# Orders within one period of a linear-attention and feed-forward block on eight cores: state sums ahead of a transpose, copies in two places, one norm earlier, another order at the end

## The chip, the cores and the metric

One Trainium2 chip, all eight cores. Each core computes two of the sixteen sequences, with its own copy of the weights, and the cores don't talk to each other. The metric is the device time of the slowest core, in microseconds (us); lower is better. Runs of one kernel are compared by their median.

## The reference, cut to what matters

Everything is in float32. A block of attention and a block of feed-forward, each behind a layer norm and each added to its input:

```python
x = x + attn(layernorm(x))         # x: 16 sequences, 1024 tokens, 256 features
x = x + ffn(layernorm(x))

def attn(x):                       # 16 heads of 16
    phi_q, phi_k = elu(x @ Wq.T) + 1, elu(x @ Wk.T) + 1
    # in chunks: state of all earlier chunks, and masked scores within the chunk
    inter = phi_q @ S_prefix;  z_inter = phi_q @ z_prefix
    scores = (phi_q @ phi_k.T) * causal_mask
    y = (inter + scores @ v) / max(z_inter + scores.sum(-1), 1e-6)
    return y @ Wo.T

def ffn(x):
    x_prev = x shifted by one token        # zero at the start of a sequence
    xr, xk = mu_r * x + (1 - mu_r) * x_prev, mu_k * x + (1 - mu_k) * x_prev
    return sigmoid(xr @ Wr.T) * (relu(xk @ Wk.T) ** 2 @ Wv.T)
```

## The kernel before

A core goes through its 2048 tokens in eight macro tiles of 256 tokens (`MACROS` = 8, `LAST` = 7), each of two tiles of 128 (`t` = 0, 1); a tile has four chunks of 32 tokens. Tile `n` is 2m + t. Each engine has its program written out by hand, and waits on semaphores; there is no scheduler. An engine does its instructions strictly in the order written, so a wait holds everything behind it.

What belongs to one macro tile i, and where it is done: VectorE takes statistics (`statistics1`) and normalises (`normal1`), GpSimd gives the reciprocal root (`rstd`). TensorE transposes (`turn_x`), ScalarE copies the rounded high part (`round_x`), VectorE the rest (`rest_x`), and all large products up to macro 5 are sums of three products of high and low parts. `queries`, `keys` and `values` follow. ScalarE takes relu and exp (`raw`), VectorE makes `phi_q` and `phi_k` (`feature_map`), and GpSimd spreads `phi_q` into `q_par` (`parity_q`). `turn_keys` brings `phi_k` back to token order for ScalarE's `k_par`. For each tile there are `scores` (32-row products), masked on VectorE (`mask_scores`, into `probs`), `state_products` (sums of a tile, copied by ScalarE's `copy_sums` and run up by GpSimd's `run_state`), and `attend`, which multiplies `probs` by `v_pair` in two halves (chunks 0 and 1, then 2 and 3) and `q_par` by the states. `normalise` on VectorE divides (`den`, `rden`, `yn`). `turn_y`, `round_y`, `rest_y`, `project_out` and `residual1` give `x2`. The second half has the same pattern: `statistics2`, `normal2`, `turn_x2`, then `keep_x2T` (ScalarE's copy of the transposes), `time_shift`, `mix` for `xk` and for `xr`, their high and low parts (`round_xk`, `rest_xk`, `round_xr`, `rest_xr`), `ffn_keys`, `ffn_gate`, `ffn_values`, `gate`, `residual`, and a store by SyncE.

The loop over i = 2 to 7 works on three macro tiles at once. TensorE's order in it: `queries(i)`, `attend(i-1,0)`, `keys(i)`, `ffn_keys(i-2)`, `attend(i-1,1)`, `values(i)`, `turn_y(i-1)`, `ffn_gate(i-2)`, `turn_keys(i)`, `project_out(i-1)`, `scores(i,0)`, `state_products(i,0)`, `turn_x(i+1)`, `ffn_values(i-2)`, `scores(i,1)`, `turn_x2(i-1)`, `state_products(i,1)`. For i = 2 `attend(1,1)` and `ffn_keys(0)` come ahead of `turn_y(1)`, and `values(2)` behind it.

ScalarE makes `v_pair` from the values in PSUM with sixteen small copies for a macro tile (`values_for_pairs`, line 522: four chunks, four slots each), which count up the semaphore `v_ready` together with four copies for the states: `COPIES` = 20 for a macro tile. Its order: the copies of chunk 0, `round_x(i+1)`, `copy_sums(2i)`, chunks 1 and 2, `keep_x2T(i-1)`, chunk 3, `round_xk(i-1)`. `attend(m,0)` waits for all twenty before its first product.

The last macro tile runs tile by tile behind the loop, with functions whose names end in `_last`, in ordinary float32 products; so do the feed-forward products of macro 6.

Of the kernel before, what the change touches and what calls it, by code (L numbers as in the profile page):

```python
# [34 lines left out]
SLOTS = P // (2 * DH)  # L35
CHUNKS = P // CHUNK
TILES = 2
# [7 lines left out]
def build(nc, x, w_q, w_k, w_v, w_o, f_r, f_k, f_v, mu_r, mu_k, out):  # L45
# [10 lines left out]
    with ctx:  # L56
# [18 lines left out]
        mu_r_sb = sb("mu_r_sb", [P, KB])  # L75
# [91 lines left out]
        def tokens(b):  # L167

            return b.rearrange("p (t n) -> p t n", t=TILES)
# [47 lines left out]
        pe_fk = sem("pe_fk")  # L217
# [230 lines left out]
        def _(act):  # L448
# [20 lines left out]
            def round_x(m):  # L469

                act.wait_ge(pe_xT, m + 1)
                if m >= 1:
                    act.wait_ge(pe_v, m)
                a.activation(xT_hi[:, :], ps_xT, ACT.Copy).then_inc(xT_hi_ready, 1)
# [39 lines left out]
                    rows = slice(0, (c + 1) * CHUNK)  # L514
                    a.activation(v_state[rows, m % 2, :, c, :, 0:DH], heads[rows], ACT.Copy).then_inc(v_ready, 1)  # L515

            def values_for_pairs(m, chunks):

                pairs = ps_v.rearrange("p t (b s r d) -> p (t b) s r d", s=SLOTS, r=2, d=DH)
                for c in chunks:  # L520
                    for slot in range(SLOTS):
                        a.activation(  # L522
                            v_pair[key_rows(slot, c), m % 2, c].rearrange(
                                "p t b r s w -> p (t b) r s w")[:, :, :, slot, 0:DH],
                            pairs[c * CHUNK:(c + 1) * CHUNK, :, slot], ACT.Copy).then_inc(v_ready, 1)
# [126 lines left out]
            for i in range(2, MACROS):  # L652
                if i >= 3:
                    copy_sums(TILES * i - 1)
                raw(i, ps_q, q_relu, q_exp, pe_q, phi_q_ready, q_raw_ready)
                if i == 2:
                    round_xk(0)
                raw(i, ps_k, k_relu, k_exp, pe_k, phi_k_ready, k_raw_ready)
                round_xr(i - 2)
                relu_keys(i - 2)  # L660
                square(i - 2)
                round_act(i - 2)
                round_y(i - 1)
                values_for_state(i)
                keys_by_token(i)
                half_sigmoid(i - 2)
                values_for_pairs(i, (0,))
                if i + 1 < MACROS:
                    round_x(i + 1)
                    copy_sums(TILES * i)  # L670
                    values_for_pairs(i, (1, 2))
                else:
                    copy_sums(TILES * i)
                    values_for_pairs(i, (1, 2, 3))
                keep_x2T(i - 1)
                if i < LAST:
                    values_for_pairs(i, (3,))
                if i <= SPLIT:
                    round_xk(i - 1)
            round_y_last(0)  # L680
# [5 lines left out]
                keep_x2T_last(t)  # L686
            for t in range(TILES):
                relu_square_last(t)
            for t in range(TILES):
                half_sigmoid_last(t)  # L690

        @block.vector
        def _(dve):
# [343 lines left out]
            for i in range(2, MACROS):  # L1037
                normalise(i - 1, 0)
                if i == 2:
                    rest_xk(0)  # L1040
                    f_low(1)
                mix(i - 2, mu_r_sb, xr, xr_hi_ready, xr_ready)
                feature_map(i, q_exp, q_relu, phi_q, q_raw_ready, (q_par_ready,), phi_q_ready)
                rest_xr(i - 2)
                normalise(i - 1, 1)
                if i + 1 < MACROS:
                    statistics1(i + 1)
                feature_map(i, k_exp, k_relu, phi_k, k_raw_ready, (pe_ktok,), phi_k_ready)
                rest_y(i - 1)
                if i + 1 < MACROS:  # L1050
                    normal1(i + 1)
                if i == 2:
                    f_high(2)
                    f_low(2)
                rest_act(i - 2)
                if i >= 3:
                    residual(i - 3)
                residual1(i - 1)
                statistics2(i - 1)
                mask_scores(i, 0)  # L1060
                if i + 1 < MACROS:
                    rest_x(i + 1)
                normal2(i - 1)
                mask_scores(i, 1)
                gate(i - 2)
                if i == LAST:
                    run_last_state()
                time_shift(i - 1)
                if i == LAST:
                    normalise(LAST, 0)  # L1070
                mix(i - 1, mu_k_sb, xk, xk_hi_ready, xk_ready)
                if i <= SPLIT:
                    rest_xk(i - 1)
# [6 lines left out]
            residual1_last(1)  # L1080
            normal2_last(0)
            normal2_last(1)
            for t in range(TILES):
                time_shift_last(t)
                mix_last(t, mu_k_sb, xk, pe_fk, xk_ready)
            gate(LAST - 1)
            for t in range(TILES):
                mix_last(t, mu_r_sb, xr, pe_r, xr_ready)
            residual(LAST - 1)
            for t in range(TILES):  # L1090
                gate_last(t)
# [2 lines left out]
        def _(pe):  # L1094
# [133 lines left out]
            def attend(m, t):  # L1228

                n = TILES * m + t  # L1230
                pe.wait_ge(probs_ready, n + 1)
                if t == 0:
                    pe.wait_ge(v_ready, COPIES * (m + 1))
                    if m >= 1:
                        pe.wait_ge(x2_ready, m)
                elif m < LAST:
                    pe.wait_ge(yn_ready, n)
                else:
                    pe.wait_ge(state_ready, n + 1)
                for half in range(2):  # L1240
                    for blk in range(KB):
                        for low in range(2):
                            for par in range(2):
                                c, g = 2 * half + low, half * PAIRS + SLOTS * blk
                                rows = slice((2 * low + par) * CHUNK, (2 * low + par + 1) * CHUNK)
                                mm(ps_y[n][rows, g:g + SLOTS], probs[:, t, c % 2, c // 2, blk, par],  # L1246
                                   v_pair[:, m % 2, c, t, blk, par],
                                   start=half == 0 and blk == 0, stop=False, skip_group_check=True)
                pe.wait_ge(state_ready, n + 1)
                for half in range(2):  # L1250
                    for blk in range(KB):
                        for low in range(2):
                            c, g = 2 * half + low, half * PAIRS + SLOTS * blk
                            if c == 0 and n % SEQ_TILES == 0:
                                continue
                            prefix = state[:, (n - 1) % STATES, blk, CHUNKS - 1] if c == 0 else \
                                state[:, n % STATES, blk, c - 1]
                            last = mm(ps_y[n][2 * low * CHUNK:2 * (low + 1) * CHUNK, g:g + SLOTS],  # L1258
                                      q_par[:, m % 2, blk, t * CHUNKS + c].rearrange("p r q -> p (r q)"),
                                      prefix, start=False, stop=True, skip_group_check=True)  # L1260
                last.then_inc(pe_y, 1)
# [170 lines left out]
            for i in range(2, MACROS):  # L1432
                queries(i)
                if i == 2:
                    turn_x2(0)
                attend(i - 1, 0)
                if i == 2:
                    pe.wait_ge(f_ready, 3)
                keys(i)
                if i == 2:  # L1440
                    attend(1, 1)
                    ffn_keys(0)
                    turn_y(1)
                    values(2)
                else:
                    ffn_keys(i - 2)
                    attend(i - 1, 1)
                    values(i)
                    turn_y(i - 1)
                ffn_gate(i - 2)  # L1450
                turn_keys(i)
                project_out(i - 1)
                scores(i, 0)
                state_products(i, 0)
                if i + 1 < MACROS:
                    turn_x(i + 1)
                ffn_values(i - 2)
                scores(i, 1)
                turn_x2(i - 1)
                state_products(i, 1)  # L1460
            attend(LAST, 0)
            attend(LAST, 1)
            turn_y_last(0)
# [3 lines left out]
            project_out_last(1)  # L1467
            ffn_gate(LAST - 1)
            turn_x2_last(0)
            turn_x2_last(1)  # L1470
            pe.wait_ge(act_k_ready, LAST)
            whole_by_token(tokens(bank_y[:, :]), f_t[:, FV - FR], act_k).then_inc(pe_fo, 1)
            for t in range(TILES):
                ffn_keys_last(t)
            for t in range(TILES):
                ffn_gate_last(t)
            for t in range(TILES):
                ffn_values_last(t)
# [25 lines left out]
```

## Time and profile before

| | before |
|---|---|
| median of 3 runs | 169.78 us (169.41 to 169.95) |
| the profiled execution | 169.68 us, span of its slowest core 168.0 us |
| spans of the eight cores | 166.7 to 168.0 us |
| granted clock of TensorE | 1.00 on all cores (0.999 on the slowest) |
| TensorE busy | 156.8 us, 93% |
| VectorE busy | 139.7 us, 83% |
| ScalarE busy | 118.8 us, 71% |
| GpSimd busy | 62.7 us, 37% |

The span is from the first to the last instruction of the slowest core; the profiled execution's own time holds what lies around it too. Products are pipelined on TensorE: in a timeline a group starts some 0.07 us before the modelled end of the one ahead of it, while the chain of waits puts them end to end. In rows PE is TensorE, DVE VectorE, ACT ScalarE, POOL GpSimd. All rows are of core 1.

### The profile page before, as it was taken

The page shows a single profiled execution, that of the slowest core. Times are in us where ns is not written, and L with a number is a line of the kernel's source. Part 1 is how long each engine was busy: PE and PEld are TensorE (multiplying, and loading weights), DVE is VectorE, ACT ScalarE, POOL GpSimd, SP SyncE. Part 2 cuts the span into 40 slices and gives each one's busy share as a digit, 9 for nine tenths or more (in the row PEclk, how much of TensorE's full clock was granted, in tenths as well). Part 3 has the DMA queues.
Part 4 walks back from the last instruction along what each step waited for, and adds up shares of the span by engine and source line. Part 5 has one row for each costly group of instructions (what it writes and reads, how often), then busy time and mean ns, then how long its engine had stood idle before and what let it go on. Part 6 is the DMA issues. An engine that isn't in the chain of part 4 may idle for free.

```text
span 168.0 us, 7412 instructions; the slowest of 8 cores (166.7 to 168.0 us)
## 1 busy us (share of the span) xinstructions
PE 156.8 (93%) x3140; PEld 141.7 (84%) x3140; DVE 139.7 (83%) x367; ACT 118.8 (71%) x300; POOL 62.7 (37%) x76
## 2 busy tenths in 40 slices
PE   5999999988799999999999999999999999989892
PEld 5998877776699899988998899889998899868691
DVE  5579979878997888988899789988898886899853
ACT  8655965776586876887787886888689779833350
POOL 5596266413241346053422245134605440400200
PEclk9999999999999999999999999999999999999999
DMA  4984000020000000230003000400010001101011
GB/s 130 197 239 124 4 4 4 6 66 0 4 0 4 4 6 0 67 68 4 0 6 125 8 0 0 129 6 4 4 62 6 4 0 41 29 4 64 0 66 62
DMA packets 6849, 6.51 MB, mean 39 GB/s; under 512 B 928, under 2 KB 6816, under 8 KB 6816
## 3 DMA queue, kind: packets, MB, share of 16 engines
q1 hardware_dynamic: 6816, 6.03, 12.5%
q8 instruction: 25, 0.41, 1.1%
q14 instruction: 8, 0.07, 0.2%
HBM read 3.93 MB, written 2.10 MB: 36 GB/s over the span
## 4 chain that ended last, share of the span: by engine, by line
PE 71%; DVE 11%; issue 10%; POOL 4%; ACT 3%; POOLq 1%; DVEq 0%
PE bank L1118 16%; PE bank L1127 14%; PE bank_scores L1222 6%; PE bank_kv L1201 5%; PE bank_y L1127 4%; PE bank_y L1246 4%; PE bank_y L1258 4%; PE bank_kv L1148 3%; PE bank L1157 2%; PE bank L1289 2%; PE bank L1185 2%; PE bank L1270 2%; DVE phi_k L805 1%; PE bank L1135 1%; POOL q_par L364 1%
## 5 line engine op out<-in xcount | busy, mean ns | idle before, releaser
L522 ACT ACTIVATE v_pair<-bank 32x128 f32<-32x128 f32 x120 | 32.8, 273 | 2.7
L357 POOL TENSOR_TENSOR rstd<-ve,minus_half 128x2 f32<-128x2 f32 x15 | 12.5, 832 | 37.3 <-DVE ve L777 37.2
L364 POOL TENSOR_TENSOR q_par<-phi_q,par_mask 128x1024 f32<-128x1024 f32 x8 | 15.5, 1942 | 18.0 <-DVE xr_lo L909 16.5
L515 ACT ACTIVATE v_state<-bank 32x512 f32<-32x512 f32 (+3 forms) x32 | 16.1, 577 | 2.8 <-PE bank L1127 2.8
L387 POOL TENSOR_TENSOR state<-kv_run,pair_mask 128x544 f32<-128x544 f32 x15 | 17.2, 1148 | 1.2
L383 POOL TENSOR_TENSOR kv_run<-kv_raw,kv_run 128x136 f32<-128x136 f32 x13 | 7.2, 556 | 26.1 <-PE bank_y L1258 11.5
L1118 PE MATMUL bank<-xT_hi,w_hi 128*128 128x256 f32 x64 | 14.4, 306 | 0.2 <-DVE xT_lo L797 0.2
L1222 PE MATMUL bank_scores<-q_par,phi_k 32*32 32x64 f32 x1024 | 13.9, 222 | 0.0
L1222 PEld LDWEIGHTS bank_scores<-q_par,phi_k 32*32 32x32 f32 x1024 | 11.2, 103 | 2.3 <-issue 0.3
L1246 PE MATMUL bank_y<-v_pair,probs 128*32 128x68 f32 x480 | 10.4, 225 | 2.5 <-issue 1.7
L1118 PE MATMUL bank<-xT_hi,w_lo 128*128 128x256 f32 x64 | 12.8, 280 | 0.0
L1118 PE MATMUL bank<-xT_lo,w_hi 128*128 128x256 f32 x64 | 12.7, 280 | 0.0
L815 DVE TENSOR_TENSOR probs<-bank_scores,causal 128x512 f32<-128x512 f32 x16 | 11.1, 691 | 1.7 <-PE bank_scores L1222 1.6
L1246 PEld LDWEIGHTS bank_y<-v_pair,probs 128*32 128x32 f32 x480 | 8.0, 109 | 4.9 <-issue 3.9
L1118 PEld LDWEIGHTS bank<-xT_hi,w_hi 128*128 128x128 f32 x64 | 9.7, 188 | 1.5 <-issue 0.3
L1201 PE MATMUL bank_kv<-v_state,k_par 128*32 128x68 f32 x512 | 10.9, 224 | 0.0
L1258 PE MATMUL bank_y<-state,q_par 128*64 128x68 f32 x232 | 10.4, 230 | 0.0
L1201 PEld LDWEIGHTS bank_kv<-v_state,k_par 128*32 128x32 f32 x512 | 8.2, 108 | 2.1 <-issue 1.2
L1118 PEld LDWEIGHTS bank<-xT_hi,w_lo 128*128 128x128 f32 x64 | 9.8, 188 | 0.0
L1118 PEld LDWEIGHTS bank<-xT_lo,w_hi 128*128 128x128 f32 x64 | 9.8, 188 | 0.0
L1258 PEld LDWEIGHTS bank_y<-state,q_par 128*64 128x64 f32 x232 | 8.3, 136 | 1.5
L532 ACT ACTIVATE yT_hi<-bank 128x512 fp32r<-128x512 f32 x7 | 4.2, 599 | 7.2 <-PE bank L1270 7.2
(195 smaller groups left out, 449.9 us busy)
## 6 DMA issues: line engine op xcount, KB each, us to landing
x_sb<-in_L_attn_x_dram SPq DMA_DIRECT2D x8, 256.0 KB, 4.7
out_dram<-out_sb SPq DMA_DIRECT2D x7, 256.0 KB, 2.5
w_nat<-in_L_attn_W_q_dram SPq DMA_DIRECT2D x1, 256.0 KB, 3.2
w_nat<-in_L_attn_W_k_dram SPq DMA_DIRECT2D x1, 256.0 KB, 5.8
w_nat<-in_L_attn_W_v_dram SPq DMA_DIRECT2D x1, 256.0 KB, 6.2
w_nat<-in_L_attn_W_o_dram SPq DMA_DIRECT2D x1, 256.0 KB, 6.8
w_nat<-in_L_ffn_W_r_dram SPq DMA_DIRECT2D x1, 256.0 KB, 7.4
w_nat<-in_L_ffn_W_k_dram SPq DMA_DIRECT2D x1, 256.0 KB, 8.4
```

The source lines that it names most:

```text
L357: g.tensor_tensor(out[:, :], ve[:, :], minus_half[:, :], ALU.pow).then_inc(signal, 1)
L364: g.tensor_tensor(q_par[:, m % 2].rearrange("p b g r q -> p (b g) r q"), phi_q[:, :, :].rearrange("p b (g q) -> p (b g) q", q=CHUNK).unsqu ...
L387: g.tensor_tensor(by_slot(n), wide(kv_run[:, n % 2]), slot_mask, ALU.mult).then_inc(state_ready, 1)
L515: a.activation(v_state[rows, m % 2, :, c, :, 0:DH], heads[rows], ACT.Copy).then_inc(v_ready, 1)
L522: a.activation(v_pair[key_rows(slot, c), m % 2, c].rearrange("p t b r s w -> p (t b) r s w")[:, :, :, slot, 0:DH], pairs[c * CHUNK:(c + 1) ...
L815: v.tensor_tensor(probs[:, t].rearrange("p l h b r q -> p l (h b r) q"), bank_scores[:, :, t * half:(t + 1) * half].rearrange("p l (g q) - ...
L1118: last = mm(ps[:, m], w[:, n, c, m * P:(m + 1) * P], o[:, c], start=j == 0, stop=j == len(parts) - 1)
L1127: last = mm(ps[:, t], o[:, c, t * P:(t + 1) * P], w[:, n, c], start=j == 0, stop=j == len(parts) - 1)
L1201: last = mm(ps_kv[32 * g:32 * g + 32, blk], k_par[:, m % 2, par, t, at:at + 32], heads[:, blk, g, par], start=blk == 0 and par == 0, stop= ...
L1222: last = mm(bank_scores[key_rows(slot, c), low, at:at + 2 * CHUNK], phi_k[rows, blk, first:first + CHUNK], q_par[rows, m % 2, blk, t * CHU ...
L1246: mm(ps_y[n][rows, g:g + SLOTS], probs[:, t, c % 2, c // 2, blk, par], v_pair[:, m % 2, c, t, blk, par], start=half == 0 and blk == 0, sto ...
L1258: last = mm(ps_y[n][2 * low * CHUNK:2 * (low + 1) * CHUNK, g:g + SLOTS], q_par[:, m % 2, blk, t * CHUNKS + c].rearrange("p r q -> p (r q)" ...
```

## The change

On TensorE, `state_products(i,1)` stands directly behind `scores(i,1)`, and `turn_x2(i-1)` behind it. `attend(m,0)` with m of 1 and above waits for all but the last eight copies before its first half, and for all before its second. On ScalarE two of the four copies of chunk 1 go ahead of `round_x(i+1)`, and two of chunk 3's ahead of `keep_x2T(i-1)`, in every iteration but the last. On VectorE, in iteration 2 alone, `normalise(1,1)` goes ahead of `rest_xr(0)`. At the end, VectorE's shift and mixes, TensorE's key and gate products and ScalarE's activations run tile by tile, and the feed-forward product of macro 6 goes ahead of the second tile's transposes.

```diff
-            def values_for_pairs(m, chunks):
+            def values_for_pairs(m, chunks, slots=range(SLOTS)):
...
-                    for slot in range(SLOTS):
+                    for slot in slots:
...
                 if i + 1 < MACROS:
+                    values_for_pairs(i, (1,), (0, 1))
                     round_x(i + 1)
                     copy_sums(TILES * i)
-                    values_for_pairs(i, (1, 2))
+                    values_for_pairs(i, (1,), (2, 3))
+                    values_for_pairs(i, (2,))
+                    values_for_pairs(i, (3,), (0, 1))
...
                 keep_x2T(i - 1)
                 if i < LAST:
-                    values_for_pairs(i, (3,))
+                    values_for_pairs(i, (3,), (2, 3))
...
                 relu_square_last(t)
-            for t in range(TILES):
                 half_sigmoid_last(t)
...
                 feature_map(i, q_exp, q_relu, phi_q, q_raw_ready, (q_par_ready,), phi_q_ready)
+                if i == 2:
+                    normalise(1, 1)
                 rest_xr(i - 2)
-                normalise(i - 1, 1)
+                if i > 2:
+                    normalise(i - 1, 1)
...
-            for t in range(TILES):
-                time_shift_last(t)
-                mix_last(t, mu_k_sb, xk, pe_fk, xk_ready)
+            time_shift_last(0)
+            mix_last(0, mu_k_sb, xk, pe_fk, xk_ready)
+            mix_last(0, mu_r_sb, xr, pe_r, xr_ready)
+            time_shift_last(1)
+            mix_last(1, mu_k_sb, xk, pe_fk, xk_ready)
             gate(LAST - 1)
-            for t in range(TILES):
-                mix_last(t, mu_r_sb, xr, pe_r, xr_ready)
+            mix_last(1, mu_r_sb, xr, pe_r, xr_ready)
...
                 if t == 0:
-                    pe.wait_ge(v_ready, COPIES * (m + 1))
+                    pe.wait_ge(v_ready, COPIES * (m + 1) - (2 * SLOTS if m >= 1 else 0))
...
                 for half in range(2):
+                    if t == 0 and half == 1 and m >= 1:
+                        pe.wait_ge(v_ready, COPIES * (m + 1))
...
                 scores(i, 1)
+                state_products(i, 1)
                 turn_x2(i - 1)
-                state_products(i, 1)
...
             turn_x2_last(0)
-            turn_x2_last(1)
             pe.wait_ge(act_k_ready, LAST)
             whole_by_token(tokens(bank_y[:, :]), f_t[:, FV - FR], act_k).then_inc(pe_fo, 1)
+            turn_x2_last(1)
             for t in range(TILES):
                 ffn_keys_last(t)
-            for t in range(TILES):
                 ffn_gate_last(t)
```

## Rows read from the trace of the kernel before

**Rows 1.** The page's head and its first part: busy us, share, instructions

```profile
span 168.0 us, 7412 instructions; the slowest of 8 cores (166.7 to 168.0 us)
...
PE 156.8 (93%) x3140; PEld 141.7 (84%) x3140; DVE 139.7 (83%) x367; ACT 118.8 (71%) x300; POOL 62.7 (37%) x76
```

**Rows 2.** Chain of waits, iterations 4, 5 and the end: start, length, what

```profile
89.69 1.42 PE bank L1127 x12
...
91.89 0.59 PE bank L1289 x4
92.48 0.61 PE bank_kv L1201 x32
93.09 1.61 PE bank L1118 x12
94.70 0.20 issue
...
109.25 0.78 PE bank_scores L1222 x53
...
157.83 1.73 PE bank_y L1142 x8
```

**Rows 3.** Timeline of ScalarE, iteration 4: start, length, operation, idle before and releaser

```profile
89.72 0.60 ACT L474 ACTIVATE xT_hi<-bank 128x512 fp32r<-128x512 f32 x1 [0.70 <-PE bank L1157]
...
90.52 2.36 ACT L522 ACTIVATE v_pair<-bank 32x128 f32<-32x128 f32 x8
92.91 0.60 ACT L540 ACTIVATE x2T<-bank 128x512 f32<-128x512 f32 x1
...
93.62 1.18 ACT L522 ACTIVATE v_pair<-bank 32x128 f32<-32x128 f32 x4
```

**Rows 4.** Timeline of VectorE, iterations 4 and 5

```profile
93.63 0.69 DVE L881 TENSOR_TENSOR shift<-x2T 128x512 f32<-128x512 f32 x1 [0.41 <-ACT x2T L544]
...
99.51 0.69 DVE L909 TENSOR_TENSOR xr_lo<-xr,xr_hi 128x512 fp32r<-128x512 f32 x1
100.55 0.17 DVE L837 TENSOR_SCALAR den<-bank_y 128x16 f32<-128x16 f32 x1 [0.34 <-PE bank_y L1258]
...
103.23 0.69 DVE L850 TENSOR_TENSOR yT_lo<-bank,yT_hi 128x512 fp32r<-128x512 f32 x1
```

**Rows 5.** Timeline of GpSimd, iteration 5

```profile
100.29 1.89 POOL L364 TENSOR_TENSOR q_par<-phi_q,par_mask 128x1024 f32<-128x1024 f32 x1 [2.15 <-DVE xr_lo L909]
```

**Rows 6.** Timeline of TensorE, iteration 5, first product of `project_out`

```profile
104.18 0.48 PE L1127 MATMUL bank_y<-w_hi,yT_hi 128*128 128x256 f32 x2
```

**Rows 7.** Timelines of GpSimd and VectorE, iteration 7

```profile
136.54 1.89 POOL L364 TENSOR_TENSOR q_par<-phi_q,par_mask 128x1024 f32<-128x1024 f32 x1 [2.15 <-DVE xr_lo L909]
...
137.64 1.34 DVE L805 SCALAR_TENSOR_TENSOR phi_k<-k_exp,k_relu 128x512 f32<-128x512 f32 x1
```

**Rows 8.** Timelines of VectorE and TensorE, iteration 2

```profile
43.70 0.68 DVE L805 SCALAR_TENSOR_TENSOR phi_q<-q_exp,q_relu 128x512 f32<-128x512 f32 x1
44.48 0.69 DVE L909 TENSOR_TENSOR xr_lo<-xr,xr_hi 128x512 fp32r<-128x512 f32 x1
45.09 0.17 DVE L837 TENSOR_SCALAR den<-bank_y 128x16 f32<-128x16 f32 x1
...
53.34 0.69 DVE L815 TENSOR_TENSOR probs<-bank_scores,causal 128x512 f32<-128x512 f32 x1
...
46.06 0.66 PE L1270 MATMUL bank<-ident,yn 128*128 128x128 f32 x4 [1.20 <-DVE yn L843]
...
54.77 0.88 PE L1222 MATMUL bank_scores<-q_par,phi_k 32*32 32x64 f32 x64
```

**Rows 9.** Timelines of TensorE and VectorE, the last macro tile

```profile
157.39 0.44 PE L1358 MATMUL bank_scores<-ident,xn 128*128 128x128 f32 x2 [0.42 <-DVE xn L965]
...
158.97 0.61 DVE L982 SCALAR_TENSOR_TENSOR xk<-shift,mu_k_sb,x2T 128x128 f32<-128x128 f32 x2
```

**Rows 10.** Timeline of TensorE, start of `attend` of macro 7

```profile
147.52 0.68 PE L1246 MATMUL bank_y<-v_pair,probs 128*32 128x68 f32 x32 [0.42 <-issue]
```

## The prediction, made before any run of the changed kernel

> **What bounds the kernel now.** I read first the page's busy shares: the execution spans 168.0 us and TensorE is busy 156.8 us of it [rows 1]. So a gain has to come from the 11 us in which TensorE waits, or from TensorE doing the same products in less time. Next I read the chain of waits. From 55 us to 134 us it runs through TensorE alone, in periods of 18.14 us (one macro tile each), and leaves it once a period: 0.20 us ahead of `attend` that no releaser is named for [rows 2]. The timeline of ScalarE names it: the last four `v_pair` copies end at 93.62 + 1.18 = 94.80, and `attend` starts at 94.90 [rows 3]. Third, the timeline of VectorE in the same period, for what comes close behind: it waits 0.41 for `x2T`, 0.34 for the second half of `attend`, and is otherwise full; its `yT_lo` ends at 103.23 + 0.69 = 103.92, and `project_out`, which needs it, starts at 104.18 [rows 4, 6]. That is 0.26 us of slack, the smallest margin that I found behind TensorE. Outside the periods TensorE stands still in the opening (1.20 us ahead of `turn_y(1)`, released by `yn`, [rows 8]) and at the end (0.42 us ahead of the second tile's `turn_x2`, [rows 9]). Each edit aims at one of these places.
>
> **TensorE's period.** Before: scores 0.78, `turn_x2` 0.59, state sums 0.61, queries 1.61, wait 0.20 [rows 2]. The same twelve products of a projection take 1.42 where they come straight behind a transpose, as `ffn_values` does behind `turn_x` [rows 2]; behind the narrow state products they take 1.61. With the state sums directly behind the scores and the transposes between them and the queries, the queries pay 1.42 and the transposes still 0.59 (they follow narrow products either way). That saves 0.19. The wait goes too: the first half of `attend` then needs chunks 0 and 1 alone, copied long before, and for the second half the remaining copies are due as follows. Two of chunk 1's copies (1.18 / 4 = 0.295 each) move ahead of `round_x`; ScalarE idles 0.70 there [rows 3], so 0.59 is covered, and if that idle time were gone `round_x` and all behind it would be up to 0.59 late. Eight copies follow as before and end at 92.88. `keep_x2T` now finds its transposes ending 0.61 later, at 93.10, and starts at about 93.13 instead of 92.91: 0.22 late. Then only two copies stand behind it: done at 93.13 + 0.71 + 0.59 = 94.43, before the second half of `attend` wants them (94.51 + 0.31). So TensorE alone gains 0.39 by the chain; by starts in the timeline (a product issues some 0.07 before its forerunner's modelled end where it need not wait) 0.45. The extra wait inside `attend` holds nothing when it is met already.
>
> **What is late next.** `time_shift` goes with `x2T`: 0.22 late relative to the scores. From there VectorE runs shift, key mix, `xk_lo`, first norm, receptance mix, `phi_q`, `xr_lo`, second norm, statistics, `phi_k`, `yT_lo`. These 9.60 us (93.63 to 103.23) hold one pause that the change removes: 0.34 as idle time, or 100.55 - (99.51 + 0.61) = 0.43 by starts, where 0.61 is the step from `xr_lo` to a norm that needn't wait (44.48 to 45.09, [rows 8]). So `yT_lo` ends at 93.85 + 9.60 - 0.43 + 0.69 = 103.71, with the 0.06 to TensorE 103.77; TensorE would start `project_out` at 104.18 - 0.45 = 103.73. The two are nearly level. Back to the next scores it is 5.00 us on TensorE whatever comes, so the period is 17.73 with the pause at 0.43, 17.82 with 0.34, and 17.69 by TensorE alone: a gain of 0.41, 0.32 or 0.45. I take 0.37, the middle of the two that VectorE's rows give. There are four such periods (scores of macro 2 to scores of macro 6). In the fifth VectorE has no statistics and no normalising of a next macro tile, so TensorE's 0.45 holds: 4 x 0.37 + 0.45 = 1.93.
>
> GpSimd is where this could be dearer. In the last period `phi_k` took 1.34 instead of 0.69 because `q_par` ran beside it: `phi_k` began at 137.64, `q_par` ended at 138.43, `phi_k` at 138.98 [rows 7]. In the other periods `phi_k` arrived after `q_par` had ended (100.29 + 1.89 = 102.18, [rows 5]). Without the pause it arrives 2.59 after `xr_lo` starts, and `q_par` ends 2.67 after: an overlap of 0.08. In the row `phi_k` ended 0.55 after `q_par`, less than its own 0.69, so 0.08 of overlap costs nothing by the row. The Trainium skill, SBUF — State Buffer, section Who interferes with whom, says that a VectorE instruction with two SBUF inputs and a GpSimd instruction that reads SBUF exclude each other, and the later one blocks until the first has ended. By that rule `phi_k` would run its whole 0.69 after `q_par`, 0.08 later each period, and the time would come out at about 167.0; the row's 0.55 shows that part of the work is done by then.
>
> **The opening.** In iteration 2 the second norm moves ahead of `xr_lo`. It can start 0.61 behind `phi_q`, at 43.70 + 0.61 = 44.31 instead of 45.09 [rows 8], so `turn_y(1)` starts 0.78 earlier, at 45.28, and not sooner than its forerunner allows (1.20 of idle time before it). `xr_lo` then starts at about 45.14 instead of 44.48, 0.66 late; `ffn_gate(0)` needs it only at 47.2. `q_par(2)` is 0.65 late too, holds `phi_k(2)` as in rows 7 to about 48.35, and `turn_keys(2)` wants that at 48.63. Behind them VectorE itself gains only about 0.14 (its work is the same, and `residual1(1)` no longer waits). So the mask of `scores(2,0)`, done at 53.34 + 0.69 - 0.14 = 53.89, is due at 54.77 - 0.77 = 54.00: just met. I count 0.77. It can lie between 0 (VectorE 0.8 late on that way) and 0.78.
>
> **The end.** In the last period the 0.42 wait ahead of `attend(7,0)` [rows 10] goes for the first half. I cost it at nothing: the norm behind it stands in VectorE's queue behind `time_shift(6)`, which decides. After that the sequence is unchanged up to `turn_x2_last`. There the FFN product of macro 6 goes ahead of the second tile's transposes, whose 0.42 wait falls away [rows 9]. In its place the second tile is late: transposes end at about 158.97 instead of 157.83, and `xk` of it came 1.75 after that before (158.97 + 0.61 - 157.83), so it is there at 160.5 to 160.7; TensorE fills the time with the first tile's keys and gate and arrives at 160.55. Then VectorE has `gate(6)` and two mixes (some 1.2 us) before the second tile's gate product, TensorE 0.9 of keys: a new wait of 0.1 to 0.3. I take 0.35 as the gain here, between 0.1 and 0.46.
>
> Sum: 0.77 + 1.93 + 0.35 = 3.05. The profiled execution took 169.68 us, 0.10 below the median of 169.78, so 166.63 becomes 166.7 on the scale of the median.
>
> **The rivals.**
> A. The opening gives nothing: `q_par(2)` and the reciprocal root of macro 3 behind it on GpSimd are 0.65 late, VectorE's normalising with them, and the mask of `scores(2,0)` comes no earlier than TensorE was there before. For it: the margin is 0.1 us. Against: the rows leave that margin. 169.78 - 2.28 = 167.5.
> B. The change doesn't take the wait away: ScalarE is some 0.4 later than I reckon, and TensorE waits for the last copies at the second half instead. Then a period gains 0.19 or so, five 0.95, the whole 2.07: 167.7. For it: `keep_x2T`, with the new wait for its transposes, still stands ahead of the last two copies. Against: 0.39 us of margin.
> C. VectorE becomes the bound by GpSimd's hold on it. If `phi_k` is held as in rows 7, each of the four periods is 0.65 longer than 17.73, that is 0.24 longer than now; 0.77 + 0.45 + 0.35 = 1.57 less 0.96 leaves 0.61: 169.2.
> D. Slower: the same hold, longer. From 0.80 us a period on (4 x 0.39 = 1.57) it eats everything; the whole `q_par`, 1.89, is its end; at 1.0 us the time is 0.8 above, 170.6. For it: VectorE runs gapless beside GpSimd from `xr_lo` on. Against: `q_par` starts 0.09 after `xr_lo` and so ends about when `phi_k` arrives; it would have to start 0.7 later.
>
> **How the numbers follow.** The forecast, every step within its bounds (166.0 to 167.2), 0.60; A 0.14; B 0.12; C 0.08; D 0.06. All of the gains at their upper ends make 0.78 + 5 x 0.45 + 0.46 = 3.49, 166.3; with the scatter of the runs (169.41 to 169.95) 165.9 is the low end. The high end, 168.2, takes in A and B and parts of both together, and leaves out C and D. Within 0.3% (0.5 us, about what a measurement tells from no change) come half of C's neighbourhood and a part of D: 0.06; slower 0.06; faster 0.88.
>
> **What would show it.** Queries of 1.42 in the chain and no idle time ahead of `attend`; periods of 17.7 to 17.8 between the scores; `shift` 2.7 to 2.8 us behind the start of the second scores (2.59 before); no idle time on VectorE ahead of the second `den`; either TensorE waiting some 0.1 for `yT_lo`, or no wait. `turn_y(1)` near 45.3, scores of macro 2's second tile near 54.0. At the end no wait ahead of the second `turn_x2`, a short one ahead of the last gate product. A `phi_k` over 1 us in the middle periods, or TensorE waiting for `v_pair` in mid-`attend`, would make it wrong; so would a mask of macro 2 that TensorE waits for.

## The result, and the profile after

The changed kernel takes 167.97 us (median of 4 runs, 167.56 to 168.12) against 169.69 beside it: a ratio of 0.9895, 95% interval 0.9871 to 0.992. Timed again later it came to 0.9896, interval 0.9876 to 0.9916. That is 1.72 us faster. The forecast was 3.05 faster, 166.7: sign and range hold, the size does not. One later run of the kernel with `xr_hi` in halves (182.78 us) and one of the kernel before (185.64 us) showed a lower granted clock on four cores, 0.83 to 0.95, and are left out of the ratios.

The rows of a run are those of its slowest core; for the changed kernel this is core 2. The page's head and first part, to be read against [rows 1]:

```profile
span 166.1 us, 7412 instructions; the slowest of 8 cores (165.1 to 166.1 us)
...
PE 156.3 (94%) x3140; PEld 141.5 (85%) x3140; DVE 139.7 (84%) x367; ACT 119.0 (72%) x300; POOL 62.6 (38%) x76
```

The span is 1.9 shorter and TensorE's busy time only 0.5: the rest is waiting that went. The chain of waits in iterations 4 and 5 (start, length, what), which answers [rows 2]:

```profile
90.19 0.79 PE bank_scores L1228 x53
90.98 0.61 PE bank_kv L1207 x32
91.59 0.60 PE bank L1297 x4
...
92.94 0.70 DVE shift L883
...
95.24 0.69 DVE xk_lo L903
...
96.68 1.45 DVE xr L894 x2
...
98.18 0.51 issue
98.69 0.59 ACT relu_k L550
99.28 0.04 issue
99.32 1.70 PE bank L1133 x12
...
108.16 0.79 PE bank_scores L1228 x53
```

Before, this chain ran through TensorE alone. Now it leaves TensorE behind `turn_x2` and goes by way of `x2T`, `shift`, the two mixes and `xr` to ScalarE's `relu_k`, and comes back at the product of line 1133. The period, from the second tile's scores of one macro tile to those of the next, is 108.16 - 90.19 = 17.97; it was 18.14. The eight cores agree on it: the first four periods took 18.10 to 18.15 before, and take 17.95 to 18.03 now. TensorE's timeline in the same iteration names the place:

```profile
90.12 0.85 PE L1228 MATMUL bank_scores<-q_par,phi_k 32*32 32x64 f32 x64
...
93.53 0.68 PE L1254 MATMUL bank_y<-v_pair,probs 128*32 128x68 f32 x32
94.14 0.69 PE L1266 MATMUL bank_y<-state,q_par 128*64 128x68 f32 x12
...
98.39 0.69 PE L1266 MATMUL bank_y<-state,q_par 128*64 128x68 f32 x16
99.32 0.50 PE L1133 MATMUL bank<-w_hi,xT_hi 128*128 128x256 f32 x2 [0.23 <-ACT relu_k L550]
...
103.09 0.48 PE L1133 MATMUL bank_y<-w_hi,yT_hi 128*128 128x256 f32 x2
```

`attend` starts at 93.53 with no idle time ahead of it, as forecast. But `values(i)` now waits 0.23 for `relu_k`, and the same 0.23 stands there in all five periods. `values` needs nothing that `relu_k` computes: the two products `ps_v` and `ps_fk` lie in the same PSUM bank, so `values` may not write until ScalarE has read the FFN keys of the macro tile before. ScalarE's timeline, against [rows 3] (idle before and releaser in brackets):

```profile
92.21 0.60 ACT L540 ACTIVATE x2T<-bank 128x512 f32<-128x512 f32 x1 [0.24 <-PE bank L1297]
...
92.93 0.58 ACT L522 ACTIVATE v_pair<-bank 32x128 f32<-32x128 f32 x2
...
98.16 0.63 ACT L571 ACTIVATE xr_hi<-xr 128x512 fp32r<-128x512 f32 x1 [0.59 <-DVE xr L894]
98.69 0.58 ACT L550 ACTIVATE relu_k<-bank 128x512 f32<-128x512 f32 x1
```

ScalarE stands idle 0.59 before `xr_hi`, waiting for VectorE's `xr`; `relu_k`, whose own input has been there since 97.85, stands behind it in the queue. VectorE's timeline, against [rows 4]:

```profile
92.94 0.69 DVE L883 TENSOR_TENSOR shift<-x2T 128x512 f32<-128x512 f32 x1 [0.63 <-ACT x2T L544]
...
96.68 1.44 DVE L894 SCALAR_TENSOR_TENSOR xr<-shift,mu_r_sb,x2T 128x256 f32<-128x256 f32 x2
...
99.43 0.17 DVE L839 TENSOR_SCALAR den<-bank_y 128x16 f32<-128x16 f32 x1
...
101.32 0.19 DVE L779 TENSOR_SCALAR ve<-mv 128x2 f32<-128x2 f32 x1
101.42 0.68 DVE L807 SCALAR_TENSOR_TENSOR phi_k<-k_exp,k_relu 128x512 f32<-128x512 f32 x1
102.13 0.69 DVE L852 TENSOR_TENSOR yT_lo<-bank,yT_hi 128x512 fp32r<-128x512 f32 x1
```

Where the time went, by starts on TensorE's timeline of the slowest core (`scores(2,1)` are the scores of macro tile 2's second tile):

| stretch | before | after | gain | forecast |
|---|---|---|---|---|
| first `turn_x2` to `scores(2,1)` | 17.12 | 16.43 | 0.69 | 0.77 |
| `scores(2,1)` to `scores(6,1)`, four periods | 72.52 | 71.88 | 0.64 | 1.48 |
| to `scores(7,1)`, the fifth | 17.76 | 17.58 | 0.18 | 0.45 |
| to `ffn_keys(6)` | 5.59 | 5.49 | 0.10 | 0 |
| to the last product | 13.13 | 12.81 | 0.32 | 0.35 |

The gains make 1.93; the first stretch starts 0.10 later, so the last product comes 1.83 earlier. Both ends came nearly as worked out. What is missing is 1.11 us in the five periods.

### The profile page after: what moved, and what is told of

Read it like the earlier page. It is cut to its first block, busy times and chain, and to the rows that moved or that the text cites. A ratio compares the mean times of both kernels' runs of the same rounds, so it can differ in the third digit from the quotient of the medians.

```text
span 166.1 us, 7412 instructions; the slowest of 8 cores (165.1 to 166.1 us)
## 1 busy us (share of the span) xinstructions
PE 156.3 (94%) x3140; PEld 141.5 (85%) x3140; DVE 139.7 (84%) x367; ACT 119.0 (72%) x300; POOL 62.6 (38%) x76
## 4 chain that ended last, share of the span: by engine, by line
PE 54%; DVE 21%; issue 14%; ACT 6%; POOL 3%; DVEq 0%; POOLq 0%
PE bank L1133 15%; PE bank_scores L1228 6%; DVE xr L894 5%; PE bank_kv L1207 5%; PE bank_y L1133 4%; PE bank_kv L1154 3%; DVE shift L883 3%; PE bank L1124 3%; DVE xk L894 3%; PE bank L1163 2%; PE bank L1297 2%; DVE xk_lo L903 2%; PE bank L1191 2%; ACT xk_hi L578 2%; PE bank L1278 2%
## 5 line engine op out<-in xcount | busy, mean ns | idle before, releaser
L894 DVE SCALAR_TENSOR_TENSOR xr<-shift,mu_r_sb,x2T 128x256 f32<-128x256 f32 x14 | 9.0, 679 | 0.0
```

The source lines that it names most:

```text
L894: v.scalar_tensor_tensor(out=out[:, c], in0=shift[:, c], scalar=mu[:, c:c + 1], in1=x2T[:, m % 2, c, 0:MACRO], op0=ALU.mult, op1=ALU.add). ...
```

## The experiments

The theory (T1): the period is now set by the loop scores, `turn_x2`, `x2T`, `shift`, `xr`, `xr_hi`, `relu_k`, `values`, and the order "state sums ahead of `turn_x2`" feeds it, since it puts `x2T` 0.22 later behind the scores. The rival: the same loss comes from elsewhere on VectorE, above all from `yT_lo`, as the prediction had it.

**Undoing the TensorE order alone, in the changed kernel** (and, below, making it alone in the kernel before):

```diff
                 scores(i, 1)
-                state_products(i, 1)
                 turn_x2(i - 1)
+                state_products(i, 1)
```

> The changed kernel with one part undone: on TensorE turn_x2(i-1) stands between scores(i,1) and state_products(i,1) again; copies, two-step wait, opening and end stay changed. Theory 1 (what bounds the changed kernel is a loop over ScalarE: scores, turn_x2, x2T, shift, xr, xr_hi, relu_k, and values(i), which wait for relu_k since both use one PSUM bank; putting turn_x2 later lengthened it): x2T comes 0.22 us sooner after the scores, relu_k too, the 0.23 us wait ahead of values goes, the queries cost 1.61 again. Period 17.87 us instead of 17.97, about 0.4 to 0.5 us less in all: 167.5 us, 0.987 of before. Theory 2 (as the prediction reckoned: the swap saves 0.19 a period on TensorE and costs nothing that binds; the rest is lost elsewhere): 0.19 more a period, about 168.9 us, 0.995 of before.

Measured: 167.54 us, ratio 0.9864 (0.9847 to 0.9881). The chain's period is 108.24 - 90.41 = 17.83, and no wait stands ahead of `values`. The chain between these scores runs through TensorE alone. So the order that was to gain 0.19 a period on TensorE costs 0.14 a period here. The first full period (macro 2 to macro 3) is the exception: it takes 18.16 against 17.98 in the changed kernel, as `turn_x2` there waits for the `xn` of VectorE's `normal2`. TensorE's timeline of this run, iteration 2:

```profile
55.44 0.66 PE L1297 MATMUL bank<-ident,xn 128*128 128x128 f32 x4 [0.23 <-DVE xn L876]
```

> The kernel before with one edit only: state_products(i,1) ahead of turn_x2(i-1) on TensorE; copies, the single wait, opening and end as before. Theory 1: x2T is 0.22 us later after the scores, and the four copies of chunk 3 behind it too; attend waits for all of them, so the period grows by about 0.2 us although the queries cost 0.19 less: 18.35 us, about 1.0 us slower, 170.7 us, 1.006 of before. Theory 2 (the swap saves 0.19 a period by itself): 168.8 us, 0.995.

Measured: 170.62 us, ratio 1.0051 (1.0036 to 1.0065): slower than before. Its period is 109.99 - 91.67 = 18.32. TensorE's timeline of that run, iteration 4:

```profile
95.68 0.68 PE L1246 MATMUL bank_y<-v_pair,probs 128*32 128x68 f32 x32 [0.59 <-issue]
```

The wait for the `v_pair` copies, 0.20 in [rows 2], became 0.59: the queries are 0.18 shorter, and the last copies, behind a later `keep_x2T`, come later after the scores (they end at 94.41 + 1.17 = 95.58, 3.98 behind the start of the scores at 91.60; it was 94.80 - 91.04 = 3.76). Without the new place of the copies, the order loses 0.18 a period.

**`relu_k` ahead of `xr_hi`** on ScalarE (from the third iteration on), so that it no longer stands behind VectorE:

```diff
-                round_xr(i - 2)
-                relu_keys(i - 2)
+                if i >= 3:
+                    relu_keys(i - 2)
+                    round_xr(i - 2)
+                else: ...
```

> The changed kernel, with relu_keys(i-2) ahead of round_xr(i-2) on ScalarE from iteration 3 on. Theory 1: relu_k starts when the keys' products end, some 0.8 us sooner, and the wait ahead of values goes; but xr_hi starts about 0.25 us later behind it, xr_lo, the second norm and yT_lo with it, and TensorE then waits for yT_lo ahead of project_out instead: the period stays within 0.1 us of 17.97, 168.0 us, 0.989 to 0.991 of before. Rival (the wait ahead of values is all that stands in the way): 0.30 a period less, five periods, 166.5 us, 0.981. Rival 2 (the wait only names the last of several that end together): the wait stays.

Measured: 167.3 us, ratio 0.9856 (0.9838 to 0.9874); period 108.15 - 90.27 = 17.88, a gain of 0.09. More than T1 gave it, far less than the 0.30 of a kernel where only `relu_k` is late. VectorE's timeline of this run:

```profile
99.12 0.69 DVE L915 TENSOR_TENSOR xr_lo<-xr,xr_hi 128x512 fp32r<-128x512 f32 x1 [0.32 <-ACT xr_hi L571]
...
100.22 0.42 DVE L849 TENSOR_TENSOR yn<-bank_y,rden 128x256 f32<-128x256 f32 x1
...
102.32 0.68 DVE L856 TENSOR_TENSOR yT_lo<-bank,yT_hi 128x512 fp32r<-128x512 f32 x1
```

and TensorE's:

```profile
100.70 0.66 PE L1282 MATMUL bank<-ident,yn 128*128 128x128 f32 x4
...
103.06 0.50 PE L1137 MATMUL bank_y<-w_hi,yT_hi 128*128 128x256 f32 x2
```

`values` is no longer held. But `xr_hi` is now later, and `xr_lo` waits 0.32 for it; behind it the second norm's `yn` ends at 100.64, just ahead of `turn_y` (100.70), and `yT_lo` at 103.00, just ahead of `project_out` (103.06), the place that the prediction had named. In the chain `turn_y` takes 0.57 instead of 0.44 and `project_out` 1.51 instead of 1.42, 0.22 together. Two paths lead through `xr`; freeing the first in this way lengthens the second, which takes back most of the gain.

**`xr_hi` in two halves**, each begun when its half of `xr` is there; this shortens both paths:

```diff
-                act.wait_ge(xr_ready, KB * (m + 1))
...
-                a.activation(xr_hi[:, :], xr[:, :], ACT.Copy).then_inc(xr_hi_ready, 1)
+                for c in range(KB):
+                    act.wait_ge(xr_ready, KB * m + 1 + c)
+                    a.activation(xr_hi[:, c], xr[:, c], ACT.Copy).then_inc(xr_hi_ready, 1)
```

> The changed kernel, with ScalarE's copy xr_hi in two halves, the first of which starts when the first of VectorE's two receptance mixes is done (the first ends 0.45 us before the second). Theory 1: both loops that run through xr_hi (relu_k to values, and xr_lo to yT_lo) shorten by about 0.2 us, the period goes from 17.97 to about 17.75: five periods, 1.0 us less, 166.9 us, 0.983 of before. Theory 2 (the bound is TensorE or VectorE elsewhere): no change, or slower by the 0.13 us that two halves cost more than one copy, 168.0 to 168.5 us, 0.990 to 0.993.

Measured: 166.80 us (median of 166.59, 166.62, 166.98 and 167.01), ratio 0.9825 (0.9807 to 0.9843); period 107.68 - 89.93 = 17.75. ScalarE's timeline, then TensorE's:

```profile
97.55 0.75 ACT L572 ACTIVATE xr_hi<-xr 128x256 fp32r<-128x256 f32 x2 [0.25 <-DVE xr L895]
98.21 0.58 ACT L550 ACTIVATE relu_k<-bank 128x512 f32<-128x512 f32 x1
```

```profile
98.13 0.69 PE L1267 MATMUL bank_y<-state,q_par 128*64 128x68 f32 x16
98.84 0.51 PE L1134 MATMUL bank<-w_hi,xT_hi 128*128 128x256 f32 x2
```

`relu_k` ends at 98.79, `values` starts at 98.84, and the trace puts no idle time ahead of it. By starts 0.08 of the hold is left (98.84 instead of 98.13 + 0.63 = 98.76; the step from that group to `values` is 0.63 before the change). One rounding cut in two, which begins earlier and ends earlier, gives back 0.22 a period. It also brings `xr_lo` forward, but `yT_lo` was not what TensorE waited for in the changed kernel. With the first experiment this settles T1: take away the lateness, and the wait goes; shorten the path, and it shrinks from 0.30 to 0.08.

**The two ends, each put back alone.**

```diff
                 feature_map(i, q_exp, q_relu, phi_q, ...)
-                if i == 2:
-                    normalise(1, 1)
                 rest_xr(i - 2)
-                if i > 2:
-                    normalise(i - 1, 1)
+                normalise(i - 1, 1)
```

> The changed kernel with the opening undone: in iteration 2 normalise(1,1) stands behind rest_xr(0) again. If the opening's gain is kept to the end (the later periods have the same length whenever they begin), it is 0.69 us slower than the changed kernel, as the chain's scores of macro 2 show: 168.7 us, 0.9935 of before. Rival (the loop that bounds the later periods takes it back, since VectorE gained only 0.14 us there): no difference, 168.0 us, 0.9895.

Measured: 168.4 us, ratio 0.9927 (0.9914 to 0.994). Against the 0.9895 of the change the opening is worth 0.0032 x 169.6 = 0.54 us, somewhat under the 0.69 by starts; the intervals hold both. `turn_y(1)` is back at 46.01, behind 1.19 of idle time.

For the end, the second tile's transposes, mixes and gate went back to the old order on all three engines.

> The changed kernel with the end undone on TensorE, VectorE and ScalarE (orders of the last macro tile as before). The end then costs 13.13 us from ffn_keys(6) to the last product instead of 12.81: 0.32 us slower than the changed kernel, 168.3 us, 0.9915 of before. Rival (the last store decides and hides it): no difference, 0.9895.

Measured: 167.99 us, ratio 0.9906 (0.9892 to 0.992). That is 0.19 us, which the times cannot tell from none; the trace has `ffn_keys(6)` to the last product at 13.13 again, against 12.81. The size rests on the traces alone.

**The copies of the state sums earlier on ScalarE**, so that GpSimd's `state` no longer runs beside `xr`:

```diff
             for i in range(2, MACROS):
-                if i >= 3:
-                    copy_sums(TILES * i - 1)
...
+                if i < LAST:
+                    copy_sums(TILES * i + 1)
                 if i <= SPLIT:
                     round_xk(i - 1)
```

> The changed kernel, with copy_sums(2i+1) ahead of round_xk(i-1) on ScalarE, where it idles 1.07 us, instead of behind it. GpSimd's state of that tile then ends before VectorE comes to the receptance mixes. Theory 1 (these mixes take 1.44 instead of 0.87 us because GpSimd's state runs beside them, and they stand in the loop that bounds the period): they take 0.87, but xk_lo meets the state's work instead and ends 0.3 to 0.7 later; net 0 to 0.25 a period less, 167.0 to 168.0 us, 0.983 to 0.9895 of before. Rival (the mixes' length does not matter or does not come from GpSimd): they stay at 1.44, no difference.

Measured: 166.91 us, ratio 0.9839 (0.9825 to 0.9853); period 107.43 - 89.62 = 17.81. VectorE's timeline of this run:

```profile
93.09 1.08 DVE L894 SCALAR_TENSOR_TENSOR xk<-shift,mu_k_sb,x2T 128x256 f32<-128x256 f32 x2
94.87 0.82 DVE L903 TENSOR_TENSOR xk_lo<-xk,xk_hi 128x512 fp32r<-128x512 f32 x1 [0.70 <-ACT xk_hi L578]
...
96.44 0.87 DVE L894 SCALAR_TENSOR_TENSOR xr<-shift,mu_r_sb,x2T 128x256 f32<-128x256 f32 x2
```

and GpSimd's:

```profile
93.96 1.18 POOL L387 TENSOR_TENSOR state<-kv_run,pair_mask 128x544 f32<-128x544 f32 x1
```

`xr` takes 0.87 instead of 1.44, and `relu_k` is early enough. The time it gave up is partly handed to `xk` (1.08, was 0.88) and `xk_lo` (0.82, was 0.69), which `state` now overlaps, and TensorE is held a little ahead of `ffn_keys`: the 24 products around it take 3.18 in the chain (3.02 with the halves).

**Both remedies, then a third, then the third without the order.** Halves of `xr_hi` together with the early sums:

> The changed kernel with both of the former: xr_hi in two halves, and copy_sums(2i+1) ahead of round_xk(i-1). By theory 1 TensorE alone is the bound then, with a period of 17.69 us by its starts, 0.06 less than with the halves alone: 166.7 us, 0.981 to 0.982 of before. Rival (the early sums make xk_lo later than they make xr earlier): 0.2 a period more than the halves alone, 168.0 us, 0.9895.

Measured: 166.94 us, ratio 0.9836 (0.9822 to 0.985); period 107.54 - 89.73 = 17.81. They do not add up: `xk_lo` again takes 0.82 beside GpSimd's `state`, and the 24 products around `ffn_keys` again 3.18. So in the next run `xk_hi` is cut in halves in the same way, to bring `xk_lo` forward.

> The changed kernel with copy_sums(2i+1) ahead of round_xk(i-1), and both xr_hi and xk_hi copied in two halves, each behind its own mix. With early sums the period was 17.81 us, and TensorE waited for xk_lo ahead of ffn_keys. Theory 1: with the first half of xk_hi copied beside the second mix xk_lo is about 0.2 us sooner, nothing but TensorE binds, the period is 17.69 by its starts: 0.1 less a period, 166.4 us, 0.9805 of before. Rival (xk_lo is held by GpSimd's state and can't come sooner): 17.8, 166.9 us, 0.9835.

Measured: 166.96 us, ratio 0.9847 (0.9828 to 0.9867); period 107.53 - 89.72 = 17.81, unmoved. VectorE's timeline, then GpSimd's:

```profile
94.75 1.03 DVE L905 TENSOR_TENSOR xk_lo<-xk,xk_hi 128x512 fp32r<-128x512 f32 x1 [0.49 <-ACT xk_hi L580]
```

```profile
94.06 1.18 POOL L387 TENSOR_TENSOR state<-kv_run,pair_mask 128x544 f32<-128x544 f32 x1
```

`xk_lo` starts 5.10 behind the scores (5.31 with the two remedies), but it takes 1.03 and ends at 95.78, which is 0.54 behind the end of `state` (95.24). What releases it is GpSimd, not ScalarE.

The last run is that kernel with the old order on TensorE (the diff of the first experiment).

> The same as the kernel with all three, but turn_x2(i-1) between scores(i,1) and state_products(i,1), as before the change. Theory 1: where no loop over ScalarE binds, the swap is worth what TensorE saves by it, 0.14 to 0.19 a period: 17.83 to 17.87, five periods, 0.7 to 0.9 us slower than with it, 167.2 us, 0.985 of before. Rival (the swap only costs, as it did in the changed kernel): as fast or faster, 166.0 to 166.4 us.

Measured: 167.52 us, ratio 0.9878 (0.9859 to 0.9898), 0.56 slower than with the order. The direction was as expected, the way was not: its period in iterations 4 and 5 is 108.27 - 90.44 = 17.83, only 0.02 longer. Most of the difference, 0.36, lies in iteration 2. TensorE's timeline there:

```profile
55.45 0.66 PE L1299 MATMUL bank<-ident,xn 128*128 128x128 f32 x4 [0.24 <-DVE xn L878]
```

The first full period waits for the `xn` of `normal2`, as in the first experiment; the state sums cover this wait when they stand first: that period is 72.53 - 54.36 = 18.17, against 71.84 - 54.03 = 17.81 with the order.

A second timing of the changed kernel, beside the last two runs:

> The changed kernel itself once more, on the chip of the two that follow: 168.0 us, 0.9895 of before by every theory; the spread between chips is what is looked at.

Measured: 167.76 us, ratio 0.9896 (0.9876 to 0.9916). The halves of `xr_hi` (0.9825) and the early sums (0.9839) are therefore about 0.6% to 0.7% faster than the changed kernel and 1.6% to 1.75% faster than the one before; between them the times decide nothing. The traces put the halves a little ahead: on all eight cores the first four periods take 17.73 to 17.77 with them and 17.80 to 17.82 with the early sums.

## Why the prediction was right in part, point by point

- **The time.** 167.97 lies outside the 166.0 to 167.2 that the prediction gave its forecast, and inside its range only because the upper end was drawn for rivals A and B. Neither of them happened, so that the range holds is luck. What made the time longer stands in no rival.
- **TensorE's period: right.** The queries take 1.42 in place of 1.61, the wait ahead of `attend` is gone, the second half of `attend` waits for nothing. `keep_x2T` stands 2.09 behind the scores (92.21 - 90.12) where it stood 1.87 (92.91 - 91.04): the 0.22 of the forecast. Rival B is out. The split of the gain is new: the copies with the two-step wait give 0.31 a period (18.14 to 17.83, the run with the old order); the order is worth a further 0.08 in the middle periods only once `xr_hi` comes in halves (17.75). No run has the halves with the old order; but the chain of the old order's period runs through TensorE alone, so an earlier `relu_k` has nothing to shorten there.
- **What is late next: this step failed.** It followed the 0.22 from `shift` down VectorE to `yT_lo` and stopped there, and it took the 0.26 ahead of `project_out` as the margin that decides. After the change `yT_lo` ends at 102.82 and `project_out` starts at 103.09, with 0.27 to spare. The step left out the branch from `xr` by ScalarE's `xr_hi` to `relu_k`, and that `values` waits for `relu_k`. It also called VectorE otherwise full, where `xk_lo` waited 0.70 for ScalarE's `xk_hi` in every period: the loop between the two engines by way of the roundings was not looked at. Before the change `relu_k` ended 0.46 ahead of `values`. ScalarE's timeline of the kernel before, then TensorE's:

```profile
99.39 0.58 ACT L550 ACTIVATE relu_k<-bank 128x512 f32<-128x512 f32 x1
```

```profile
91.04 0.85 PE L1222 MATMUL bank_scores<-q_par,phi_k 32*32 32x64 f32 x64
...
99.80 0.69 PE L1258 MATMUL bank_y<-state,q_par 128*64 128x68 f32 x16
100.43 0.50 PE L1127 MATMUL bank<-w_hi,xT_hi 128*128 128x256 f32 x2
```

  100.43 - 99.97 = 0.46, of which about 0.05 passes in any case between the one and the other (99.27 to 99.32 after). So there was 0.41 of margin. `relu_k` came 0.22 later behind the scores (98.69 - 90.12 = 8.57, it was 99.39 - 91.04 = 8.35). TensorE came to `values` 0.49 earlier: the product group ahead of it starts 98.39 - 90.12 = 8.27 behind the scores, and it was 99.80 - 91.04 = 8.76 (the forecast's 0.45, and 0.04 by which the 24 products around `ffn_keys` were shorter). 0.41 - 0.49 - 0.22 = -0.30, and by starts TensorE loses just that (99.32 instead of 98.39 + 0.63), of which the trace shows 0.23 as idle time. What is left at `values` is 0.19, of which 0.17 arrives at the next scores. The prediction did take the lead and the lateness from `yT_lo`'s margin; `relu_k`'s stands in none of its lists.
- **The size of the periods** follows: four at 0.16 in the mean instead of 0.37. The fifth was costed at TensorE's full 0.45 because VectorE has less work in it; `relu_k` does not care, and the same 0.23 stands there: 0.18.
- **GpSimd (C and D): out.** In the middle periods `phi_k` took 0.68 and ended at 102.10. GpSimd's timeline of the same iteration:

```profile
99.59 1.89 POOL L364 TENSOR_TENSOR q_par<-phi_q,par_mask 128x1024 f32<-128x1024 f32 x1 [2.15 <-DVE xr_lo L911]
```

  By its start `phi_k` overlaps `q_par` by 0.06 (101.42 against 101.48), much as the prediction reckoned. But this start stands 0.09 ahead of the end of `ve`, the instruction in front of it, as it does where GpSimd is idle (before: 102.53 against 102.62), and `ve` itself ends at 101.51, behind `q_par`. So by these rows `phi_k` came to its work only when `q_par` had ended. The rule of the Trainium skill that was weighed there (SBUF — State Buffer, Who interferes with whom) would have had it end 0.07 later; these periods cannot test it, since it was `ve` that met the end of `q_par`.
- **The opening: right in its sum.** `turn_y(1)` came at 45.37 (45.28 forecast, with the whole program 0.10 later by then), behind 0.40 of idle time instead of 1.20 [rows 8]. `q_par(2)` did hold VectorE, not at `phi_k` but one instruction ahead of it, and `yT_lo` came 0.07 late for `project_out`. Rival A is out: the mask of macro 2 was done in time. 0.69 against 0.77.
- **The end: right.** No wait ahead of the second transposes, and the gate product of the second tile starts at 160.11, just behind the second mix's end at 160.06; it takes 1.10 in the chain where the first tile's took 0.87, the short wait that was forecast. 0.32 against 0.35. That the stretch ahead of it gained 0.10 had been costed at nothing.

## What to carry to other kernels

When an edit gives the bound engine a lead and makes its feeders later, list every wait in that engine's queue, those for the reuse of a buffer or PSUM bank included, and take from each margin both the lead and the lateness; a margin of 0.41, nearly twice the lateness of 0.22, was not enough here. Follow each late tile along all its readers, not along one engine's queue. An order that saves time on the bound engine can be a loss where a loop runs through the others, and the place to mend is then the loop (here one rounding cut in halves), not the order.

## What the runs showed of the hardware

- VectorE is held by GpSimd in small instructions too. VectorE's timeline of the changed kernel, iteration 2, then GpSimd's:

```profile
46.90 1.01 DVE L779 TENSOR_SCALAR ve<-mv 128x2 f32<-128x2 f32 x1
47.83 0.68 DVE L807 SCALAR_TENSOR_TENSOR phi_k<-k_exp,k_relu 128x512 f32<-128x512 f32 x1
```

```profile
45.99 1.89 POOL L364 TENSOR_TENSOR q_par<-phi_q,par_mask 128x1024 f32<-128x1024 f32 x1 [6.40 <-DVE xr_lo L911]
```

  `ve` works on two elements a partition, with one input; it takes 0.17 where GpSimd is idle. Here it took 1.01 and ended at 47.91, 0.03 behind `q_par` (47.88). In the middle periods it takes 0.18 to 0.19 and ends 0.02 to 0.03 behind `q_par` as well (101.51 against 101.48). The same section of the Trainium skill (SBUF — State Buffer, Who interferes with whom) says that a `tensor_scalar` can enter a mode that uses the ports shared with GpSimd, and then contends; this trace agrees.
- A held instruction with two inputs ends about 0.55 behind its holder, not its own 0.69: `phi_k` in the last period before (138.43 to 138.98) and after (137.42 to 137.97), `xk_lo` with the early sums (95.14 to 95.69) and with all three remedies (95.24 to 95.78).
- The 1.44 of `xr` is such a hold: `state` runs beside it from 96.33 to 97.45. With GpSimd elsewhere `xr` takes 0.87. It stood in the trace of before as well, and no step of the prediction used it.
